# Rotary softmax sums inverted by small matmuls, identity matmuls moved to the output bank, and a replanned order of work

## The chip, the cores and the metric

One Trainium2 chip, all 8 of its cores. Every core runs the same program on its own inputs, with no communication between cores. The metric is the device time of the slowest core in microseconds (us), the median over runs. Before the change it is 723.35 us (three runs, 721.0 to 723.89).

A core has a matmul engine (PE; its weight loads are listed as PEld), a vector engine (DVE), a scalar engine for functions and copies (ACT, ScalarE), GpSimd (POOL) and SyncE (SP), which here only issues DMAs. Each executes its own instructions strictly in order and waits on semaphores for the others. Matmul results go to PSUM, which has 8 banks of 512 float columns by 128 partitions.

## The reference

The input `x` is [2, 2048, 256] in float32. Four residual blocks follow each other; each normalizes its input first (`ln`).

```python
x = x + attention_a(ln(x))   # 8 heads of 128, keys/values from 2 latent groups of 32, causal
x = x + ffn(ln(x))           # 256 -> 704 -> 256, silu gate, inputs and weights rounded blockwise to 4-bit floats
x = x + attention_b(ln(x))   # 16 heads of 16, one shared key/value head, rotary positions, biases, causal
x = x + ffn(ln(x))
```

Both attentions are softmax attentions over all earlier tokens:

```python
att = softmax(where(causal, q @ k.T * scale, -inf)); out = att @ v; out = out @ Wo (+ bo)
```

The 4-bit rounding takes, for each block of 16 numbers, the largest absolute value over 6 as scale, divides, rounds to the grid 0, 0.5, 1, 1.5, 2, 3, 4, 6 and multiplies back.

## The kernel before

Four cores share one batch element. Each core computes the first attention ("latent") and the first feed-forward for all 2048 tokens of its batch element, in 4 chunks of 512 tokens (16 tiles of 128), and of the second attention ("own", "rotary" in tile names) and the second feed-forward only its own quarter, 4 tiles of 128 rows, one in each chunk. The chunks are taken in the order 0, 1, 3, 2.

**An attention unit.** In the latent half a unit is one group of four heads in one chunk (8 units), in the rotary half one chunk with all heads of the core's own rows (4 units, `u`). For each unit the kernel first finds the row maxima: a `piece` is one matmul of queries against up to 512 keys into one of three slot banks (`ps_slot`, or the sums bank `ps_sums` in the rotary half), and DVE reduces it (`latent_piece_max` L1548 and L1552, `rotary_piece_max` L2304 and L2306). PE turns the maxima (`turn`), DVE splits them into high and low parts, and SP loads these as two more rows of the query stack (`load_max`). Then `scores` matmuls go into three scores banks, ScalarE exponentiates them into `probs` (L1402, L2055), and `values` multiplies them with the value tiles into the one output bank `ps_out` (L1285, L1953), in column tiles: four head groups write 32 partitions each. A unit's pieces of the last chunk, with all its keys, can start only when the keys of every chunk up to it are stacked; since chunk 2 is projected last, unit 2 (chunk 3) waits for chunk 2.

**Dividing by the sums, rotary half.** The value tiles carry a column of ones, so row 16 of each group of 32 partitions of `ps_out` holds the softmax sums. After a unit's last `values`, ScalarE copies `ps_out` to `rotary_out` (`keep`, L2125). SP gathers the four sum rows into a [128, 16] tile (`gather`, 4 DMAs, L1797), DVE takes the reciprocal (`invert`, L2333), SP writes it to DRAM (`write`, L1802) and reads it back four times, each spread over 32 partitions (`spread`, 4 DMAs, L1812), and GpSimd multiplies (`divide`, L2220). Only then PE may project the unit's rows (`proj`, L1975). The latent half divides in the same manner; that is not changed.

**A feed-forward tile.** 16 tiles `t` of the first feed-forward and 4 of the second (`t` 16 to 19, one for each rotary unit). Each is a long chain: `proj` (PE) and its addition to the residual (DVE, L2339), statistics (DVE), `tile_rstd` (POOL, L2225), `tile_shift` (DVE), `center` (ACT, L2145), eight DVE jobs that quantize the row and a scaling on POOL (L2232), `turn_xq` (PE), `products` with gate and up weights (PE, L1997), silu (ACT), product (DVE), eight jobs to quantize the 704 hidden values (DVE, L2369 to L2383), scaling (POOL, L2239), `turn_h` (PE, L2008), `down` (PE, L2016), addition to the residual (DVE, L2409).

**Between the halves.** When all four latent tiles of a chunk are done, the rotary half normalizes it: statistics on DVE, `own_rstd` on GpSimd (L2186), `own_shift` on DVE, the normalization on ScalarE (L2042), `turn_x` (PE, L1846), `query` (PE, L1857 and L1861) and `key` (PE, L1870 and L1873), rotary products and splitting, `turn_k` and `turn_q` into the stacks. After the last tile SP also copies the core's own rows into `x_own` (`own_rows`, L1783), and GpSimd adds the output bias to them (`own_bo`, L2215).

**The order.** Nobody writes the order of instructions by hand. `plan_latent`, `plan_own` and `tile` list some thousands of jobs, each with an engine, an assumed length in ns, the jobs it follows, whether it takes a PSUM bank (`holds`), and for DMAs how long after its issue the data land (`lands`). `Plan.run` simulates all engines greedily: among jobs that can start within 100 ns of the earliest, it takes the one with the longest tail of work behind it; `LEAN` adds a bonus in ns to the rank of a kind of job. `Plan.LAG` is the assumed hand-over time between two engines. The resulting order is fixed at build time, and each engine executes its part in that order whatever the real times are.

**Identity matmuls.** TensorE's clock is granted at two levels, and the kernel fills planned gaps of PE with matmuls of an identity matrix that nobody reads. `Plan.keep_warm` walks PE's planned jobs: where a gap is over 300 ns and PE was used less than 0.62 of the stretch before, it puts 0.85 of the gap, counted from the moment when the target bank is free, in units of 230 ns, at least one. `Banks.keep_warm` (L853) emits them into the bank which the job is about to fill, hence behind the wait for that bank (`free_slot`).

## Time and profile before

| | us |
|---|---|
| median of 3 runs | 723.35 |
| profiled execution, own time | 720.5 |
| its span on the slowest core (core 6), first to last instruction | 718.7 |
| spans of the cores 0 to 7 | 715.6, 718.2, 709.1, 716.2, 714.5, 717.8, 718.7, 710.2 |
| mean granted TensorE clock of the cores 0 to 7 | 0.979, 0.974, 0.988, 0.979, 0.981, 0.976, 0.974, 0.988 |
| busy on core 6: PE, DVE, ACT, POOL | 687.2, 571.2, 381.1, 284.1 |

The page shows one execution on its slowest core. [...] "Idle" before an instruction names what its engine waited for.

### The profile page before, as it was taken

To read this page: it belongs to the slowest core of one execution; us is meant where nothing else is said; L and a number is where in the kernel's file an instruction comes from. 1 tells how busy PE (TensorE), PEld (TensorE's weight loads), DVE (VectorE), ACT (ScalarE), POOL (GpSimd) and SP (SyncE) were. 2 spreads that over 40 slices of the span, in tenths; PEclk is the share of its full clock that TensorE was granted. 3 is DMA by queue.
4 is the path that set the end of the run, shared out by engine and by line. 5 is a ranking of instruction groups with operands and counts; after the bars stand their busy time and mean duration, and the time that the engine had idled before them with its cause. 6 is when DMAs were issued, how large, how long until landed. Compare 5 with 4: busy or idle time off the path is not lost.

```text
span 718.7 us, 13234 instructions; the slowest of 8 cores (709.1 to 718.7 us)
## 1 busy us (share of the span) xinstructions
PE 687.2 (96%) x4085; PEld 394.9 (55%) x4085; DVE 571.2 (79%) x1416; ACT 381.1 (53%) x775; POOL 284.1 (40%) x307
## 2 busy tenths in 40 slices
PE   8998999999999999999899999999879999999997
PEld 4555645545545545456576887878534333344654
DVE  2367898999897998968998999999848999826533
ACT  3442535633546755748777553535535607769611
POOL 5321028643966866865666533432221001002020
PEclk9997899999999999999999999999969999999999
DMA  8682040031000000000000120000100000000000
GB/s 239 147 191 76 1 106 18 2 76 42 5 1 3 17 1 2 17 2 1 16 0 1 33 58 1 1 1 1 31 0 3 16 2 15 2 16 1 20 20 7
DMA packets 22301, 21.48 MB, mean 30 GB/s; under 512 B 8634, under 2 KB 16828, under 8 KB 22204
## 3 DMA queue, kind: packets, MB, share of 16 engines
q1 hardware_dynamic: 20988, 18.28, 10.0%
q0 software_dynamic: 768, 1.57, 0.9%
q10 hardware_dynamic: 480, 0.79, 0.5%
q8 instruction: 37, 0.61, 0.4%
q14 instruction: 28, 0.23, 0.1%
HBM read 11.29 MB, written 0.62 MB: 17 GB/s over the span
## 4 chain that ended last, share of the span: by engine, by line
PE 68%; DVE 16%; issue 8%; ACT 4%; DMA 2%; POOL 1%; SPq 0%; POOLq 0%; ACTq 0%; DVEq 0%
PE ps_slot L1215 10%; PE ps_scores L1261 9%; PE ps_out L1285 7%; PE ps_out L1953 4%; PE ps_slot L1997 4%; PE ps_scores L1933 3%; PE ps_slot L1907 3%; PE ps_sums L1308 3%; DVE latent_piece_max L1548 2%; PE ps_slot L2016 2%; PE ps_scores L1997 2%; ACT probs L2055 2%; PE ps_scores L1185 2%; DMA x_tok<-in_x 1%; PE ps_slot L1971 1%
## 5 line engine op out<-in xcount | busy, mean ns | idle before, releaser
L1402 ACT ACTIVATE probs<-ps_scores 128x512 f32<-128x512 f32 (+1 forms) x320 | 150.4, 543 | 119.4 <-PE ps_scores L1261 52.5
L1487 POOL TENSOR_TENSOR latent_both<-probs 128x512 f32<-128x512 f32 (+2 forms) x144 | 161.9, 1142 | 66.8 <-ACT probs L1402 57.0
L1548 DVE TENSOR_REDUCE latent_piece_max<-ps_slot 128x1 f32<-128x512 f32 x192 | 120.3, 681 | 14.0 <-PE ps_slot L1215 13.3
L1215 PE MATMUL ps_slot<-latent_k_stack,latent_q_stack 96*128 96x512 f32 (+3 forms) x320 | 118.4, 422 | 1.6 <-DVE latent_piece_max L1552 0.8
L1261 PE MATMUL ps_scores<-latent_q_stack,latent_k_stack 98*128 98x512 f32 (+1 forms) x320 | 110.6, 403 | 1.4 <-ACT probs L1402 1.1
L2055 ACT ACTIVATE probs<-ps_scores 128x512 f32<-128x512 f32 (+3 forms) x160 | 73.8, 555 | 50.4 <-PE ps_scores L1933 30.6
L1215 PEld LDWEIGHTS ps_slot<-latent_k_stack,latent_q_stack 96*128 96x128 f32 x320 | 57.6, 194 | 49.2 <-DVE latent_piece_max L1548 18.0
L1261 PEld LDWEIGHTS ps_scores<-latent_q_stack,latent_k_stack 98*128 98x128 f32 x320 | 61.8, 197 | 19.5 <-ACT probs L1402 10.2
L1552 DVE CUSTOM_DVE_ANT_0 ps_slot<-ps_slot,future_q 128x128 f32<-128x128 f32 (+3 forms) x128 | 60.0, 514 | 14.5 <-PE ps_slot L1215 13.9
L1285 PE MATMUL ps_out<-probs,latent_v_tiles 128*32 128x512 f32 (+3 forms) x640 | 67.4, 539 | 0.0
L2239 POOL TENSOR_TENSOR rotary_quantized<-rotary_h_work,rotary_h_scale 128x704 f32<-128x704 f32 x20 | 28.9, 1446 | 76.7 <-DVE rotary_h_work L2383 76.7
L1933 PE MATMUL ps_scores<-rotary_q_stack,rotary_k_stack 98*128 98x512 bf16 (+3 forms) x160 | 50.0, 354 | 1.5 <-ACT rotary_q_stack L2076 0.6
L1907 PE MATMUL ps_slot<-rotary_k_stack,rotary_q_stack 96*128 96x512 bf16 x121 | 44.2, 390 | 3.8 <-DVE rotary_piece_max L2304 3.7
L2304 DVE TENSOR_REDUCE rotary_piece_max<-ps_slot 128x1 f32<-128x512 f32 x72 | 45.3, 675 | 0.5 <-PE ps_slot L1907 0.4
L2383 DVE SCALAR_TENSOR_TENSOR rotary_h_work<-rotary_h_bits,rotary_h_work 128x704 f32<-128x704 f32 x40 | 35.5, 887 | 3.7 <-ACT rotary_h_bits L2150 3.3
L2016 PE MATMUL ps_slot<-w_down_T,rotary_hidden_T 128*128 128x256 f32 x144 | 35.1, 396 | 1.7 <-ACT rotary_hidden_T L2095 1.7
L2306 DVE CUSTOM_DVE_ANT_0 ps_slot<-ps_slot,future_own 128x512 f32<-128x512 f32 x49 | 33.4, 717 | 3.6 <-PE ps_slot L1907 3.6
L1953 PE MATMUL ps_out<-probs,rotary_v_tiles 128*32 128x512 f32 (+3 forms) x320 | 35.0, 557 | 0.0
L2225 POOL TENSOR_TENSOR tile_rstd<-tile_spread,minus_half 128x1 f32<-128x1 f32 x20 | 12.2, 612 | 56.8 <-DVE tile_spread L2353 55.7
L1285 PEld LDWEIGHTS ps_out<-probs,latent_v_tiles 128*32 128x32 f32 x640 | 16.8, 110 | 30.1 <-issue 24.5
L1308 PE MATMUL ps_sums<-latent_both,ones 128*32 128x512 f32 (+2 forms) x288 | 33.1, 531 | 0.0
L2016 PEld LDWEIGHTS ps_slot<-w_down_T,rotary_hidden_T 128*128 128x128 f32 x144 | 28.1, 198 | 6.4 <-issue 1.7
(304 smaller groups left out, 1249.2 us busy)
## 6 DMA issues: line engine op xcount, KB each, us to landing
latent_q_stack<-w_gate_up_T_high SPq DMA_DIRECT2D x28, 128.0 KB, 2.4
x_tok<-in_x SPq DMA_DIRECT2D x4, 512.0 KB, 9.4
latent_q_stack<-w_gate_up_T_low SPq DMA_DIRECT2D x14, 128.0 KB, 2.4
latent_inverse_all<-latent_inverse SPq DMA_DIRECT2D x28, 64.0 KB, 2.0
latent_k_stack<-latent_k_part POOLq DMA_DIRECT2D x24, 64.0 KB, 3.8
raw_gu<-in_w_gu SPq DMA_DIRECT2D x1, 1408.0 KB, 12.7
probs<-in_wqT_a SPq DMA_DIRECT2D x1, 1024.0 KB, 9.1
probs<-in_wo_a SPq DMA_DIRECT2D x1, 1024.0 KB, 8.6
```

What stands on the lines that cost most here:

```text
L1215: nc.tensor.matmul(out[:, 0:w], stacks.q[0:MROW, u % att.ring, row * P:(row + 1) * P], stacks.k[0:MROW, g % att.kv_groups, c * CH:c * CH + ...
L1261: last = nc.tensor.matmul(out[:, off:], stacks.k[:, g % att.kv_groups, n * P:(n + 1) * P], stacks.q[:, u % att.ring, bank * CH + off:(bank ...
L1285: last = nc.tensor.matmul(ps_o[32 * h:32 * h + 32, off:], stacks.v[:, n, vg:vg + 32], probs[:, s % att.probs_slots, h, off:], start=n == 0 ...
L1402: nc.scalar.activation(probs[:, s % att.probs_slots, bank, off:], ps_s[number % SCORE_BANKS][:, off:], ACT.Exp, scale=att.scale).then_inc( ...
L1487: nc.gpsimd.tensor_tensor(both[:, a % SUM_BUFFERS, bank, off:], probs[:, 2 * pair % att.probs_slots, bank, off:], probs[:, (2 * pair + 1) ...
L1548: nc.vector.reduce_max(piece_max[:, u, row, c:c + 1], scored, AX_X).then_inc(slot_read, 1)
L1552: nc.vector.tensor_tensor_reduce(out=scored, in0=scored, in1=kept["future_q"][:, CH - w:CH], scale=1.0, scalar=3 * NEG, op0=ALU.add, op1=A ...
L1907: nc.tensor.matmul(out[:, 0:w], stacks.q[0:MROW, own_chunk, row * P:(row + 1) * P], stacks.k[0:MROW, 0, c * CH:c * CH + w], start=True, st ...
L1933: last = nc.tensor.matmul(out[:, :, off:], stacks.k[:, 0, n * P:(n + 1) * P], att.heads_of(stacks.q[:, units[u][1], bank * CH:(bank + 1) * ...
L1953: last = nc.tensor.matmul(att.heads_of(ps_o[32 * h:32 * h + 32, :], off), stacks.v[:, n, 0:32], att.heads_of(probs[:, s % att.probs_slots, ...
L2016: last = nc.tensor.matmul(out[:, 0:D], hidden_t[:, c, :], w_down[:, c, :], start=c == 0, stop=c == HB - 1)
L2055: nc.scalar.activation(att.heads_of(probs[:, s % att.probs_slots, bank], off), att.heads_of(ps_s[number % SCORE_BANKS][:], off), ACT.Exp, ...
```

## The change

1. **Rotary sums.** The jobs `gather`, `write`, `spread` and the GpSimd `divide` of the four rotary units go, with their tiles and semaphores. `turn_sums` (PE) multiplies `rotary_out`, as weights, with four columns of the identity, four times, so that the sums stand transposed in 16 columns of a slot bank; DVE takes the reciprocal from there; `inverse` (PE) multiplies each such column, broadcast to 32 weight columns, with the identity, 16 times, which spreads the inverses over the partitions in a slot bank; DVE multiplies `rotary_out` with that bank. `proj` of the unit waits for this. The last unit of the latent half still uses its own DMAs.
2. **Identity matmuls.** For PE jobs that start before the first latent `values` job, they are emitted ahead of the waits, into the output bank, which nothing uses until then, and their count starts when PE is free (`spare`). Everywhere, a gap over 700 ns is now filled whatever the use of the stretch before.
3. **Lengths.** Many assumed lengths and hand-over times in the plan are set to other values, `own_rows` gets a landing time.
4. **Ranks.** `LEAN` gets other values throughout.

```diff
 LEAN = {
-    "latent": {"exp": -500, "from_piece": 15000, "high_w": 15000, "round": -4000, "scores": -500, "sums": -500, "turn_gu": 15000, "values": -8000},
-    "own": {"exp": 1000, "from_turn_k": -8000, "keep": 4000, "key": -1000, "piece": -2000, "query": 1000, "scores": 15000, "shift": 4000, "stats": 8000, "turn_h": 4000, "x_high": -4000},
+    "latent": {"add": 8250, "from_piece": 14550, "keep": 15350, "piece": -2000, "query": 20000, "round": 1800, "stack": -17150, "sums": -1000, "turn": -5800, "turn_gu": 1000, "values": -8600},
+    "own": {"down": -500, "from_down": 19900, "from_inverse": -15400, "from_key": 2200, "from_proj": 22500, "from_query": -4250, "key": -1100, "moments": 76850, "piece": 1600, "scores": 11000, "shift": -4500, "spread_eps": 10400, "turn": 17100, "turn_h": 5450, "turn_sums": 14050, "turn_tables": -600, "turn_xq": -4000, "values": 3450},
 }
...
-    LAG = {("PE", "DVE"): 290, ("PE", "ACT"): 200, ("ACT", "PE"): 220, ("DVE", "PE"): 230, ("DVE", "DVE"): 110,
-           ("ACT", "ACT"): 110, ("PE", "PE"): 0}
+    LAG = {("PE", "DVE"): 190, ("PE", "ACT"): 190, ("ACT", "PE"): 170, ("DVE", "PE"): 230, ("DVE", "DVE"): 110,
+           ("ACT", "ACT"): 110, ("PE", "PE"): 0, ("DVE", "ACT"): 120, ("ACT", "DVE"): 136, ("POOL", "DVE"): 75, ("POOL", "PE"): 95,
+           ("POOL", "ACT"): 75, ("ACT", "POOL"): 180, ("DVE", "POOL"): 160}
...
+        first = self.starts["latent", "values", 0]
...
-            if key in self.open_at:
-                at = max(free, self.open_at[key])
+            spare = start < begins < first
+            if spare or key in self.open_at:
+                at = free if spare else max(free, self.open_at[key])
                 used = sum(max(0.0, min(e, begins) - max(b, begins - window)) for b, e in busy[-60:])
                 count = int(0.85 * (begins - at - 100) / column)
-                if used < share * window and begins - free > 300:
-                    count = min(max(count, 1), int(window * 3 / column))
+                if begins - free > 300 and (used < share * window or begins - free > 700):
+                    count = min(max(count, 0 if spare else 1), int(window * 3 / column))
                     self.warm[key] = count
+                    if spare:
+                        self.spare.add(key)
...
-            p.job("gather", "SP", ("gather", u), 2450, [("keep", u)], lands=2400)
-            p.job("invert", "DVE", ("invert", u), 200, [("gather", u)])
-            p.job("gather", "SP", ("write", u), 350, [("invert", u)], lands=2200)
-            p.job("gather", "SP", ("spread", u), 1750, [("write", u)], lands=2200)
-            p.job("divide", "POOL", ("divide", u), 1300, [("spread", u)], port=True)
-
-    p.job("own", "SP", ("own_rows",), 2500, [("from", "down", t) for t in range(TILES)] + over)
-    p.job("own_bo", "POOL", ("own_bo",), 1800, [("own_rows",)], port=True)
+            p.job("divide", "PE", ("turn_sums", u), 500, [("keep", u)], holds=True)
+            p.job("divide", "DVE", ("from", "turn_sums", u), 250, [("turn_sums", u)] + earlier("inverse", u - 2), frees=("turn_sums", u))
+            p.job("divide", "PE", ("inverse", u), 900, [("from", "turn_sums", u)], holds=True)
+            p.job("divide", "DVE", ("from", "inverse", u), 600, [("inverse", u)], frees=("inverse", u))
+
+    p.job("own", "SP", ("own_rows",), 2600, [("from", "down", t) for t in range(TILES)] + over, lands=2400)
+    p.job("own_bo", "POOL", ("own_bo",), 2300, [("own_rows",)], port=True)
...
     def free_slot(self, pe, key, ident16):
 
+        self.warm_spare(key, ident16)
         if self.schedule.prior[key] is not None:
             self.wait_freed(pe, self.schedule.prior[key])
-        self.keep_warm(key, self.slot(key), ident16)
+        self.warm_own(key, self.slot(key), ident16)
         return self.slot(key)
...
+        def turn_sums(op):
+            u = op[1]
+            out = free_slot(op)
+            pe.wait_ge(out_kept, u + 1)
+            for n in range(CH // P):
+                last = nc.tensor.matmul(out[:, n * GH:(n + 1) * GH], o_t[:, u, n * P:(n + 1) * P], ident[:, dim::32], start=True, stop=True)
+            last.then_inc(slot_filled, 1)
+
+        def inverse(op):
+            u = op[1]
+            out = free_slot(op)
+            wait_freed(pe, ("turn_sums", u))
+            for n in range(CH // P):
+                for h in range(GH):
+                    by_row = inverse_turned[u % 2][:, n * GH + h:n * GH + h + 1].to_broadcast([P, 32])
+                    last = nc.tensor.matmul(out[32 * h:32 * h + 32, n * P:(n + 1) * P], by_row, ident[:], start=True, stop=True)
+            last.then_inc(slot_filled, 1)
...
-            nc.vector.reciprocal(inverse_sq[u % 2][:], sums_sq[u % 2][:]).then_inc(inverse_ready, 1)
+            nc.vector.reciprocal(inverse_turned[u % 2][:], slot(("turn_sums", u))[:, 0:GH * CH // P]).then_inc(slot_read, 1)
+
+        def divide(u):
+            wait_filled(dve, ("inverse", u))
+            nc.vector.tensor_tensor(o_t[:, u], o_t[:, u], slot(("inverse", u))[:], ALU.mult).then_inc(slot_read, 1)
```

Of the assumed lengths (ns), those spoken of below: `center` 400 to 510, `turn` 60 to 320, `key` of the rotary half 2000 to 2330, its `query` 2600 to 3600, its `normalize` 1400 to 1990, its `norm` 2400 to 1900, `tile_rstd` 600 to 515.

## Rows read from the trace of the kernel before

**Rows 1.** The page: busy time of PE, and the chain that ended last by engine

```profile
PE 687.2 (96%) x4085; PEld 394.9 (55%) x4085; DVE 571.2 (79%) x1416; ACT 381.1 (53%) x775; POOL 284.1 (40%) x307
PE 68%; DVE 16%; issue 8%; ACT 4%; DMA 2%; POOL 1%; SPq 0%; POOLq 0%; ACTq 0%; DVEq 0%
```

**Rows 2.** Spans and granted clocks of three cores

```profile
core 2: 709.1 us, clock 0.988
...
core 6: 718.7 us, clock 0.974
core 7: 710.2 us, clock 0.988
```

**Rows 3.** Stretches of core 6: length; busy per engine (count); PE clock; DMA share; GB/s

```profile
64.00:76.00 12.00, 12.00 (x44) 7.62 (x47) 7.69 (x23) 5.63 (x13) 0.00 (x0) 0.50 0.01 3
342.00:504.00 162.00, 157.35 (x939) 120.54 (x937) 155.54 (x395) 95.92 (x186) 74.95 (x81) 1.00 0.06 13
...
526.00:539.00 13.00, 12.61 (x47) 5.04 (x46) 6.47 (x17) 5.23 (x13) 0.72 (x1) 0.54 0.00 0
541.00:590.00 49.00, 48.05 (x277) 16.93 (x274) 47.34 (x109) 21.59 (x48) 3.46 (x6) 1.00 0.03 7
594.00:674.00 80.00, 78.46 (x483) 33.19 (x482) 52.04 (x121) 63.22 (x131) 8.43 (x10) 0.98 0.03 8
```

**Rows 4.** The same view of core 2, for the same work as 64 to 76

```profile
62.00:69.00 7.00, 6.74 (x44) 4.53 (x45) 6.33 (x22) 4.75 (x12) 0.00 (x0) 1.00 0.01 2
```

**Rows 5.** Chain in time (start, length): two rows of core 6, one of core 2

```profile
27.01 1.00 PE ps_scores L1164 x16
...
75.90 0.99 PE ps_out L1285
...
69.04 1.64 PE ps_out L1285 x16
```

**Rows 6.** Timeline of core 6 at 63: start, length, instruction, [idle before <- releaser]

```profile
63.13 0.68 DVE L1541 TENSOR_TENSOR w_gate_up_T_low<-ps_scores,w_gate_up_T_high 128x512 fp32r<-128x512 f32 x1
...
63.87 0.61 PE L853 MATMUL ps_scores<-ident 128*128 128x512 bf16 x1 [1.87 <-DVE w_gate_up_T_low L1541]
```

**Rows 7.** Timeline of core 6, 508 to 595, the turn to the last rotary chunk

```profile
508.68 1.99 PE L1873 MATMUL ps_scores<-rotary_wkv,rotary_xn_T 128*128 128x48 f32 x16
...
518.42 0.17 DVE L2257 TENSOR_SCALAR own_spread<-own_moments 128x4 f32<-128x4 f32 x1
...
521.28 2.34 POOL L2215 TENSOR_TENSOR x_own<-x_own,rotary_bo 128x1024 f32<-128x1024 f32 x1 [6.10 <-DMA x_own<-x_tok]
...
523.58 1.02 POOL L2186 TENSOR_TENSOR own_rstd<-own_spread,minus_half 128x4 f32<-128x4 f32 x1
...
524.83 2.07 ACT L2042 ACTIVATE rotary_xn<-x_tok,own_shift,own_rstd 128x256 f32<-128x256 f32 x4 [3.39 <-DVE own_shift L2266]
...
525.46 1.21 PE L1907 MATMUL ps_slot<-rotary_k_stack,rotary_q_stack 96*128 96x512 bf16 x2 [3.48 <-DVE rotary_piece_max L2304]
...
532.74 3.64 PE L1861 MATMUL ps_slot<-rotary_wq,rotary_xn_T 128*32 128x512 f32 x16
...
594.96 5.99 ACT L2055 ACTIVATE probs<-ps_scores 128x512 f32<-128x512 f32 x12 [16.58 <-PE ps_scores L1933]
```

**Rows 8.** Timeline of core 6 from 674 to the end

```profile
674.20 0.60 ACT L2125 ACTIVATE rotary_out<-ps_out 128x512 f32<-128x512 f32 x1 [1.70 <-PE ps_out L1953]
...
676.60 2.75 PE L2016 MATMUL ps_slot<-w_down_T,rotary_hidden_T 128*128 128x256 f32 x12
...
678.81 0.24 DVE L2333 RECIPROCAL rotary_inverse_sq<-rotary_sums_sq 128x16 f32<-128x16 f32 x1
...
686.35 1.27 POOL L2220 TENSOR_TENSOR rotary_out<-rotary_out,rotary_inverse 128x512 f32<-128x512 f32 x1
...
687.77 1.97 PE L1975 MATMUL ps_slot<-rotary_wo,rotary_out 128*128 128x256 f32 x8 [0.44 <-ACT rotary_hidden_T L2095]
...
711.57 4.51 PE L2016 MATMUL ps_slot<-w_down_T,rotary_hidden_T 128*128 128x256 f32 x12 [0.83 <-ACT rotary_hidden_T L2095]
```

119 lines of the change are left out of this document (50 added, 69 removed).

## The prediction

> **What bounds the kernel now.** I read the page first: TensorE (PE) is busy 96% of the span and carries 68% of the chain that ended last, VectorE (DVE) 16%, and 8% is "issue" [rows 1]. An average of that kind hides three stages with different limits, so next I took the spans of the cores. Cores 2 and 7 end at 709.1 and 710.2 us with a mean granted clock of 0.988, the slowest, core 6, at 718.7 with 0.974 [rows 2]. All cores run one program, so that 9.6 us is no work.
>
> The windows say where it is. Core 6 ran 64 to 76 us at a granted clock of 0.50 (the 1.2 GHz level); core 2 did the same work in 62 to 69 at 1.00 (2.4 GHz) [rows 3, 4]. The chains of the two cores agree: the first probability-times-value group starts at 75.90 on core 6 and at 69.04 on core 2, 6.9 us apart [rows 5]. Before core 6 lost its clock, PE stood for 1.87 us until DVE had read a scores bank at 63.13 + 0.68, and only then came the one identity matmul planned for that wait (L853) [rows 6]. The identity matmuls were planned from the moment the target bank is free, so they could not fill a wait for that very bank.
>
> The second weak stage is the turn from the last latent-side tile to the last rotary chunk. Its variance is there at 518.42 + 0.17, but GpSimd's `own_rstd` starts only at 523.58: in its queue stands the addition of the bias to `x_own`, which waits until 521.28 for its DMA and takes 2.34 [rows 7]. PE then stands 3.48 us and runs 526 to 539 at 0.54, where the 16 records of the query projection take 3.64 [rows 3, 7]. Nothing later covers this: from 541 to 590 DVE is busy 47.3 of 49 us, with row maxima, and ScalarE sits idle 16.58 us until the third unit's maxima are done and its scores come [rows 3, 7].
>
> The third is the end. The last unit's output is copied at 674.20 + 0.60. Four DMAs gather its sums, DVE inverts them at 678.81, a DMA writes and four more spread them, and GpSimd multiplies at 686.35; the output projection begins at 687.77 [rows 8]. From there the last tile is one serial chain through its down projection at 711.57, which takes 4.51 [rows 8].
>
> **The change, part by part.** Durations are those of the profiled run, whose own time is 720.5 (span 718.7 and 1.8 around it); the median shown is 723.35, 2.85 above it.
>
> *Rotary sums by matmul.* Per unit nine DMAs, a DVE reciprocal of 0.24 and a GpSimd product of 1.27 [rows 8] go; PE gets `turn_sums` and `inverse`, DVE keeps the reciprocal and gets the product. `turn_sums` is 4 float matmuls, 8 records, with a full 128-column weight load and 4 moving columns. The nearest row, the key projection, has 16 such loads with 48 moving columns in 1.99 [rows 7], so 8 are 1.0; the 8 records of the output projection with 256 columns, 1.97 [rows 8], are the upper bound, and half of the first, 0.5, the lower, as only a twelfth of its columns move. `inverse` is 16 matmuls, 32 records, 32 weight columns and 128 moving ones. 16 records of 256 columns take 1.00 by the chain [rows 5], so 2.0 above, half of it (half the columns) below; I take 1.4. The product reads 128x512 from PSUM: 0.68, as the row with that shape [rows 6]. Removed SP work is worth nothing by itself; SP is not waited for elsewhere.
>
> At the end the new chain is 674.80 + 1.0 + 0.24 + 1.4 + 0.68 + about 0.4 for four hand-overs = 678.5, 9.2 earlier than 687.77. Not all is kept. PE has down projections of other tiles to do, one at 676.60 of 2.75 [rows 8] and a second, and DVE quantizes another tile meanwhile. The new jobs and the last tile's first steps share with these: I give back 2.2 (most of one such projection) and take 7.0. Ends: 3.7 (both projections go first) and 11.0 (all 9.2, and the last down projection at 2.75 instead of 4.51).
>
> The other three units cost. Units 0 and 1 close while DVE is full, so two products, 1.4, PE's part hidden behind DVE. Unit 2 closes in 594 to 674, where PE is busy 78.5 of 80 and DVE 52.0 [rows 3]: 2.4 of PE. Together 3.8 lost (1.5 to 7).
>
> [...]
>
> *Identity matmuls in the output bank.* Until the first `values` job, they are issued ahead of the waits and counted from the moment PE is free. The 1.87 us wait takes some 6 of about 0.25 each instead of 1 behind it [rows 6]. This costs nothing while the planned gap is there (0.85 of it is filled); where it is not, 0.25 each. I expect 5.5 of the 6.9 us back on the late cores. Ends: -2 (eight of them in front of real work) and 8.5, not more, because core 7 at 710.2 [rows 2] had no such loss.
>
> *Lengths and landings.* `own_rows` now lands 2.4 us after issue and `own_bo` takes 2.3, so the planner, which takes the job that can begin soonest, should put `own_rstd` (input ready at 518.6) ahead of `own_bo` (ready near 521.3). Then it starts up to 4.8 us earlier. ScalarE may be in exponentials at that time, so I count its normalization, now at 524.83, 3.4 to 4.7 earlier [rows 7]. If the 3.5 us stand of PE shrinks with it, the clock stays up and 13 us at 0.54 give back up to 13 x 0.46 = 6, of which the query records alone are 1.8. Ends 3.4 and 4.7 + 5 = 9.7; I take 7.0, nearer the upper.
>
> *New ranks.* From 342 to 504 the clock is full, PE is busy 157.4 and DVE 155.5 of 162 [rows 3]: a better order has little to win and a worse one can lose. I take 0, from -5 to +5.
>
> **Sum.** 7.0 + 5.5 + 7.0 - 3.8 = 15.7. The profiled run would go from 720.5 to 704.8, the median, if it lies above it by the same 2.85, to 707.7. Part of that scatter may be the early clock itself, which goes; I say 706.
>
> **Rivals.**
> R1, the early clock still falls. For: core 2 runs the same instructions with the same waits on DVE and kept its clock, so it is not that stand alone; the pieces before it wait for DVE one by one, and for gaps planned at 0.3 to 0.37 us the new rule gives no identity matmul where the old gave one. Against: the wait that is now filled is the last long one ahead of the fall. 706 + 5.5 = 711.5. [...]
> R2, the middle clock still falls. The order is mended, but PE still stands for the normalization, which needs 2 us and the transposes behind it. Against: most of the stand is GpSimd's queue. 706 + 4.5 = 710.5.
> R3, all three mend fully and the new order helps: 15.7 becomes 25 to 28. About 695.
> R4, the other side: the new order starves DVE between 342 and 504. The ranks lift the tiles' short DVE jobs (`from_proj`, `moments`, `from_down`) by 10 to 77 us over pieces; DVE executes in order, so each such job that is planned a little before its input arrives stops all pieces behind it. For: where the order ties DVE to PE, as from 594 to 674, it is busy 52 of 80 us. Against: the lengths are nearer to the trace now (`own_bo` takes 2.34, was said to be 1.8 and is now 2.3; `center` and the hand-overs likewise). Each point of DVE's share there is 1.6 us; from 10 points on the gain is gone, at 14 the time is 728.
> [...]
>
> **Chances.** Forecast 0.48 (its own range 700 to 710.5), R1 0.17, R2 0.12, R3 0.10, R4 0.10, R5 0.03. No change means within 0.5%, 719.7 to 727.0, about what a measurement can tell. R1, R2 and R5 together, or a mild R4, fall there: 0.06; most of R4 is beyond: 0.08; faster 0.86. R3 sets the low end, 693; leaving out R4, the high end is 719.
>
> **What would show it.** Right: six cores at a granted clock of 1.00 between 18 and 80 and their spans within 2 us of cores 2 and 7; `own_rstd` ahead of the `x_own` addition and no stretch at 0.5 after 515; the last `rotary_wo` projection 3 to 4 us after the last copy of the output instead of 13; `inverse` at 1 to 2 us. Wrong: a half-clock stretch in a new place, DVE's share under 90% between 342 and 504, or PE identity matmuls that end later than the input they wait for.

## The result

The kernel after takes 695.55 us (median of 4 runs, 694.04 to 696.22), the kernel before 723.62 in the same call (721.00 to 724.33): ratio 0.9628, 95% interval 0.9600 to 0.9656, that is 26.9 us. The prediction was 706.0 with a range of 693 to 719. The measured time lies in that range, but outside the forecast's own 700 to 710.5. In some executions of six of the kernels here cores show a lower clock and take longer (at the most 795.47 us, one die at a mean clock of 0.81, with the new lengths alone, whose other figures are 716.11 to 725.22); they are left out of every figure, 2 of the 4 with the bias addition moved among them. The profiled run of the kernel after took 696.22, its span 694.4. The page and the spans:

```profile
PE 673.9 (97%) x4197; PEld 397.1 (57%) x4197; DVE 564.5 (81%) x1420; ACT 378.2 (54%) x773; POOL 277.7 (40%) x303
PE 80%; DVE 11%; issue 5%; ACT 3%; POOL 0%; POOLq 0%; ACTq 0%; DVEq 0%
```

```profile
core 3: 681.2 us, clock 1.000
core 4: 694.4 us, clock 0.983
```

Two cores now keep the full clock up to the last microseconds, which none did before [rows 2]. Undisturbed, the program ends at 681; the metric, the slowest core, is 13 above that. In the profiled run it is one core that lost its clock early. The other three timed runs have their slowest cores at 694.2, 692.2 and 693.3 and their fastest at 680.8 to 682.1, and in each of them three or four cores end above 688 with a mean clock of 0.983 to 0.988. By that clock three or four cores usually lose what one loses in the profile; there is no trace of those runs to show where.

Where the slowest core loses is a stretch of core 4 in the windows (columns as in [rows 3]); the other windows are for the places that the prediction named:

```profile
62.50:82.00 19.50, 19.50 (x78) 13.15 (x82) 12.36 (x34) 6.96 (x16) 0.00 (x0) 0.50 0.01 2
344.00:506.00 162.00, 159.88 (x953) 122.25 (x952) 152.73 (x387) 91.96 (x180) 73.88 (x79) 1.00 0.06 13
516.00:519.00 3.00, 2.82 (x12) 2.15 (x12) 3.00 (x10) 1.85 (x4) 0.40 (x2) 0.50 0.00 0
602.00:654.00 52.00, 51.72 (x435) 25.87 (x431) 27.68 (x78) 38.84 (x83) 3.54 (x6) 1.00 0.01 2
```

The first answers the first of [rows 3]: the early half clock is still there on this core, now 19.5 us long. What the two levels mean in speed shows on core 2, whose identity matmuls of 512 columns start every 0.427 us at a granted 0.50 (from 20.3 us on) and every 0.216 at 1.00. That is 1.20 and 2.37 columns per ns, and it is what the runs show of the prediction's 1.2 and 2.4 GHz. The 13 us at 0.54 in the middle have become 3 on this core (7 at half clock on cores 1 and 6, 3 on core 5, none on the others), and the stretch before that is as full as it was. The core's timeline shows PE just ahead of the early fall:

```profile
57.74 1.03 PE L1231 MATMUL ps_slot<-latent_k_stack,latent_q_stack 96*128 96x512 f32 x2
62.38 0.77 PE L1278 MATMUL ps_scores<-latent_q_stack,latent_k_stack 98*128 98x512 f32 x1 [3.61 <-issue]
```

PE stood 3.61 us in front of the first latent scores. These need unit 0's row maxima in the query stack. SyncE issues their DMAs (L1138) right behind the feed-forward weights (L995, L996; 1408 and 704 KB):

```profile
47.88 0.59 SPq L995 DMA_DIRECT2D raw_gu<-in_w_gu  x1
48.51 1.20 SPq L996 DMA_DIRECT2D raw_down<-in_w_down  x1
50.00 2.62 SPq L1138 DMA_DIRECT2D latent_q_stack<-latent_max_part  x2
```

On core 3 the weights were issued at 45.69 and 47.06, and the same scores began at 58.55 with no stand. The weights landed 13.3 us after their last issue on core 4, 9.5 on core 3. The DMA list of the same two cores, for issues between 49 and 53.5 us (median from issue to landing; core 4 first), shows the maxima themselves late:

```profile
latent_q_stack<-latent_max_part SPq DMA_DIRECT2D x2, 8.0 KB, 10.1
```

```profile
latent_q_stack<-latent_max_part SPq DMA_DIRECT2D x2, 8.0 KB, 6.5
```

All sixteen of these DMAs on core 4 have a median of 1.8. So PE stood for the maxima. That it was the weights that held them up is a supposition so far, which an experiment below tests.

The end of core 4, which answers [rows 8]:

```profile
654.79 0.60 ACT L2136 ACTIVATE rotary_out<-ps_out 128x512 f32<-128x512 f32 x1 [1.71 <-PE ps_out L1942]
...
656.15 0.95 PE L1953 MATMUL ps_slot<-ident,rotary_out 128*128 128x4 f32 x8
657.13 0.26 DVE L2339 RECIPROCAL rotary_inverse_turned<-ps_slot 128x16 f32<-128x16 f32 x1 [2.82 <-PE ps_slot L1953]
...
658.17 1.08 PE L1965 MATMUL ps_slot<-ident,rotary_inverse_turned 128*32 128x128 f32 x32
659.32 0.69 DVE L2343 TENSOR_TENSOR rotary_out<-rotary_out,ps_slot 128x512 f32<-128x512 f32 x1 [0.49 <-PE ps_slot L1965]
...
660.52 1.99 PE L1986 MATMUL ps_slot<-rotary_wo,rotary_out 128*128 128x256 f32 x8 [0.25 <-ACT rotary_hidden_T L2106]
...
688.97 2.86 PE L2027 MATMUL ps_slot<-w_down_T,rotary_hidden_T 128*128 128x256 f32 x12 [0.31 <-ACT rotary_hidden_T L2106]
```

The last output projection starts 5.1 us after the output copy has ended, before it was 13.0 (674.80 to 687.77). From the projection to the end it is 33.9 us instead of 30.9.

Next, landmarks of cores at full clock, each the start of the last instruction of a kind, in the kernel before and after (the core of before loses 1.7 us to half clock at 498 and some 7 behind 519):

| kernel, core | first latent values | last latent exponential | last own turn_x | last row-max piece | last own exponential | end |
|---|---|---|---|---|---|---|
| before, 2 | 69.0 | 387.9 | 522.2 | 619.8 | 664.3 | 709.1 |
| after, 3 | 68.4 | 379.6 | 505.5 | 596.5 | 639.6 | 681.2 |
| after is earlier by | 0.6 | 8.3 | 16.7 | 23.3 | 24.7 | 27.9 |

Of 27.9 us, 16.7 are won before the last chunk's `turn_x`, where at most 3 of them can be the clock's. The own rows' landing, which the prediction had under the middle turn, accounts for 4.5 of these (517.7 instead of 522.2 in the second table below). For the other 12 the prediction had nothing.

### The profile page after: what moved, and what is told of

The parts are those of the page before. It is cut to its first block, busy times and chain, and to the rows that moved or that the text cites. A ratio compares the mean times of both kernels' runs of the same rounds, so it can differ in the third digit from the quotient of the medians.

```text
span 694.4 us, 13430 instructions; the slowest of 8 cores (681.2 to 694.4 us)
## 1 busy us (share of the span) xinstructions
PE 673.9 (97%) x4197; PEld 397.1 (57%) x4197; DVE 564.5 (81%) x1420; ACT 378.2 (54%) x773; POOL 277.7 (40%) x303
## 3 DMA queue, kind: packets, MB, share of 16 engines
q0 software_dynamic: 768, 1.57, 0.9%
## 4 chain that ended last, share of the span: by engine, by line
PE 80%; DVE 11%; issue 5%; ACT 3%; POOL 0%; POOLq 0%; ACTq 0%; DVEq 0%
PE ps_slot L1231 11%; PE ps_scores L1278 11%; PE ps_out L1302 8%; PE ps_slot L2008 6%; PE ps_out L1942 4%; PE ps_scores L1922 4%; PE ps_sums L1325 4%; PE ps_slot L1896 3%; PE ps_slot L2027 3%; PE ps_scores L2008 2%; PE ps_out L857 2%; DVE rotary_piece_max L2310 2%; PE ps_scores L2027 2%; PE ps_scores L1201 1%; PE ps_scores L1281 1%
## 5 line engine op out<-in xcount | busy, mean ns | idle before, releaser
L1504 POOL TENSOR_TENSOR latent_both<-probs 128x512 f32<-128x512 f32 (+2 forms) x144 | 160.0, 1135 | 76.6 <-ACT probs L1419 56.9
L1231 PE MATMUL ps_slot<-latent_k_stack,latent_q_stack 96*128 96x512 f32 (+3 forms) x320 | 122.8, 427 | 1.1 <-DVE latent_piece_max L1565 0.6
L1278 PE MATMUL ps_scores<-latent_q_stack,latent_k_stack 98*128 98x512 f32 (+1 forms) x320 | 116.6, 408 | 4.0 <-issue 3.6
L1231 PEld LDWEIGHTS ps_slot<-latent_k_stack,latent_q_stack 96*128 96x128 f32 x320 | 59.4, 195 | 42.2 <-DVE latent_piece_max L1565 17.4
L1278 PEld LDWEIGHTS ps_scores<-latent_q_stack,latent_k_stack 98*128 98x128 f32 x320 | 62.3, 197 | 29.2 <-ACT probs L1419 18.1
L1922 PE MATMUL ps_scores<-rotary_q_stack,rotary_k_stack 98*128 98x512 bf16 (+3 forms) x160 | 48.1, 349 | 0.4
L2161 ACT ACTIVATE rotary_h_bits<-rotary_h_bits,lift 128x704 f32<-128x704 f32 x20 | 17.7, 886 | 34.3 <-DVE rotary_h_bits L2389 34.2
L2027 PE MATMUL ps_slot<-w_down_T,rotary_hidden_T 128*128 128x256 f32 x144 | 33.4, 382 | 0.3 <-ACT rotary_hidden_T L2106 0.3
L1942 PE MATMUL ps_out<-probs,rotary_v_tiles 128*32 128x512 f32 (+3 forms) x320 | 33.4, 534 | 0.0
```

Of the source, the lines that this page charges most:

```text
L1231: nc.tensor.matmul(out[:, 0:w], stacks.q[0:MROW, u % att.ring, row * P:(row + 1) * P], stacks.k[0:MROW, g % att.kv_groups, c * CH:c * CH + ...
L1278: last = nc.tensor.matmul(out[:, off:], stacks.k[:, g % att.kv_groups, n * P:(n + 1) * P], stacks.q[:, u % att.ring, bank * CH + off:(bank ...
L1504: nc.gpsimd.tensor_tensor(both[:, a % SUM_BUFFERS, bank, off:], probs[:, 2 * pair % att.probs_slots, bank, off:], probs[:, (2 * pair + 1) ...
L1922: last = nc.tensor.matmul(out[:, :, off:], stacks.k[:, 0, n * P:(n + 1) * P], att.heads_of(stacks.q[:, units[u][1], bank * CH:(bank + 1) * ...
L1942: last = nc.tensor.matmul(att.heads_of(ps_o[32 * h:32 * h + 32, :], off), stacks.v[:, n, 0:32], att.heads_of(probs[:, s % att.probs_slots, ...
L2027: last = nc.tensor.matmul(out[:, 0:D], hidden_t[:, c, :], w_down[:, c, :], start=c == 0, stop=c == HB - 1)
```

## Experiments

Four kernels are the kernel before with one part of the change, four the kernel after with one part undone, and four try the slowest core's losses. "Worth" is the difference of the ratios times 722 us. An undisturbed core is one that loses at most 2 us to half clock (some 3.4 us spent there) before the end of its row maxima. The new ranks alone on the kernel before were not run.

### One part on the kernel before

The lengths alone (jobs, latencies between engines, own rows), with the old ranks:

```diff
-    LAG = {("PE", "DVE"): 290, ("PE", "ACT"): 200, ("ACT", "PE"): 220, ("DVE", "PE"): 230, ("DVE", "DVE"): 110,
+    LAG = {("PE", "DVE"): 190, ("PE", "ACT"): 190, ("ACT", "PE"): 170, ("DVE", "PE"): 230, ("DVE", "DVE"): 110,
...
-        p.job("scale_w", "POOL", ("scale_w", n), 900, [("round", n, 7)], port=True)
+        p.job("scale_w", "POOL", ("scale_w", n), 745, [("round", n, 7)], port=True)
```

> The kernel before with one part of the change: the lengths of jobs, the latencies between engines and the landing of the own rows as traced; ranks as before, sums by DMA, identity matmuls as before. Theory A (order hardly matters apart from the own rows): own_rstd comes ahead of the x_own addition, the middle turn gains 3 to 7 us, the rest within 3 us: 715 to 721 us. Rival B (lengths and ranks are a pair, searched together): the old ranks don't fit the new lengths and the time is the same or worse, 722 to 732 us. Rival C (the lengths alone give the gain of the new order): 8 to 15 us gained, 708 to 715 us.

Measured: ratio 1.0007 (0.9973 to 1.0040), worth nothing; rival B at its mild end, although the own rows' landing, worth 8 us by itself (next), is among these edits. If the two add up, the rest of the lengths cost about 8 with the old ranks. Undisturbed core 4 had its last latent exponential at 412.5 and ended at 710.4; its run, at 716.11, is the fastest of this kernel, the others took 722.5 to 725.2.

The own rows' landing alone:

```diff
-    p.job("own", "SP", ("own_rows",), 2500, [("from", "down", t) for t in range(TILES)] + over)
-    p.job("own_bo", "POOL", ("own_bo",), 1800, [("own_rows",)], port=True)
+    p.job("own", "SP", ("own_rows",), 2600, [("from", "down", t) for t in range(TILES)] + over, lands=2400)
+    p.job("own_bo", "POOL", ("own_bo",), 2300, [("own_rows",)], port=True)
```

> The kernel before with one edit: the load of the core's own rows is planned with its landing of 2400 ns and the addition after it with 2300 ns, nothing else. Theory A (GpSimd stood in front of own_rstd and this alone let the middle clock fall): the middle turn gains 3.4 to 7 us, 716 to 720 us. Rival B (the clock falls there for another reason, the stand of the turn itself): 0 to 2 us gained, 721.5 to 724 us.

Measured: 0.9889 (0.9855 to 0.9922), 8.0 us gained, theory A and a little more. Timeline of core 6:

```profile
512.38 1.02 POOL L2186 TENSOR_TENSOR own_rstd<-own_spread,minus_half 128x4 f32<-128x4 f32 x1 [3.48 <-DVE own_spread L2257]
...
514.19 2.06 ACT L2042 ACTIVATE rotary_xn<-x_tok,own_shift,own_rstd 128x256 f32<-128x256 f32 x4
514.40 2.35 POOL L2215 TENSOR_TENSOR x_own<-x_own,rotary_bo 128x1024 f32<-128x1024 f32 x1 [1.00 <-DMA x_own<-x_tok]
```

GpSimd does `own_rstd` ahead of the addition, and the half clock after 515, 13 us long in [rows 3], is gone on all eight cores; the early one is still there on five.

The identity matmuls alone:

```diff
+            spare = start < begins < first
+            if spare or key in self.open_at:
+                at = free if spare else max(free, self.open_at[key])
...
+        self.warm_spare(key, ident16)
```

> The kernel before with one part of the change: identity matmuls into the unused output bank before the first values, and the rule that adds some in stands over 0.7 us. Theory A (the matmuls hold the early clock): six cores show 1.00 between 18 and 80 us and 4 to 6 us are gained, 717 to 719 us. Rival B (the early fall comes from one stand that the schedule doesn't see, since PE waits there for a transfer that lands later than planned): the slowest core still shows half clock between 60 and 80 us, and the time is within 2 us of before, 721 to 725 us.

Measured: 0.9861 (0.9824 to 0.9898), 10.0 us gained, more than either theory. No core shows half clock between 60 and 80. On core 0:

```profile
61.04 2.12 PE L857 MATMUL ps_out<-ident 128*128 128x512 bf16 x9
63.18 0.50 PE L1278 MATMUL ps_scores<-latent_q_stack,latent_k_stack 98*128 98x512 f32 x1
```

With the old order the planner sees the wait for the maxima and puts nine identity matmuls ahead of the first scores. The half clock in the middle is also shorter (1.7 us of loss on cores 0, 1 and 4, up to 6.8 on the others), which I had not expected. The edit also carries the second rule, which fills every stand over 0.7 us; no run takes the two rules apart.

The matmul sums alone:

```diff
-            p.job("gather", "SP", ("gather", u), 2450, [("keep", u)], lands=2400)
...
-            p.job("divide", "POOL", ("divide", u), 1300, [("spread", u)], port=True)
+            p.job("divide", "PE", ("turn_sums", u), 500, [("keep", u)], holds=True)
...
+            p.job("divide", "PE", ("inverse", u), 900, [("from", "turn_sums", u)], holds=True)
+            p.job("divide", "DVE", ("from", "inverse", u), 600, [("inverse", u)], frees=("inverse", u))
```

> The kernel before with one part of the change: the rotary sums turned, inverted and spread by small matmuls instead of DMAs; ranks, lengths of the other jobs, latencies and identity matmuls as before. Theory A (the tail was held by the DMA chain): the last projection starts 4 to 7 us after its unit's output copy instead of 13, and 3 to 7 us are gained, about 717 to 720 us. Rival B (the gain in the kernel after comes from the new order, not from this part): the tail's own projection comes early but units 0 to 2 and a changed order give it back, 722 to 726 us.

Measured: 0.9973 (0.9955 to 0.9990), 1.9 us gained, less than theory A's 3 to 7 and more than rival B has. On core 0 the last projection starts 6.9 us after the start of the last output copy (13.6 on core 2 of before), and the end comes 31.9 after it (29.2 before): 6.7 won, 2.7 given back. The time from the last row-max piece to that copy is 50.1 us instead of 46.6: 3.5 lost to the added jobs and the order, which also has room for rival B.

### One part undone in the kernel after

The ranks (the line of the latent half; that of the own half likewise):

```diff
-    "latent": {"add": 8250, "from_piece": 14550, "keep": 15350, "piece": -2000, "query": 20000, "round": 1800, "stack": -17150, "sums": -1000, "turn": -5800, "turn_gu": 1000, "values": -8600},
+    "latent": {"exp": -500, "from_piece": 15000, "high_w": 15000, "round": -4000, "scores": -500, "sums": -500, "turn_gu": 15000, "values": -8000},
```

> The kernel after with the ranks of before. Theory A (the ranks searched anew with the lengths as traced are what shortened the latent stage and the stretch between 390 and 505 us by 12 to 16 us on undisturbed cores): those cores end at 693 to 700 instead of 681, and the time is 705 to 712 us. Rival B (lengths as traced alone do it, any ranks serve): undisturbed cores at 681 to 685, 694 to 698 us. Rival C (the new ranks undo what the other parts gave on the old ones): under 690 us.

Measured: 0.9897 (0.9862 to 0.9931). Without the new ranks 19.4 of the 26.9 us are gone; undisturbed core 7 ends at 703.4. Theory A, and more than it said.

The lengths, the edit of the first experiment turned round:

```diff
-        p.job("scale_w", "POOL", ("scale_w", n), 745, [("round", n, 7)], port=True)
+        p.job("scale_w", "POOL", ("scale_w", n), 900, [("round", n, 7)], port=True)
...
-    p.job("own_bo", "POOL", ("own_bo",), 2300, [("own_rows",)], port=True)
+    p.job("own_bo", "POOL", ("own_bo",), 1800, [("own_rows",)], port=True)
```

> The kernel after with the job lengths, latencies and the own rows' landing of before; the new ranks, the matmul sums and the identity matmuls stay. Theory A (ranks and lengths are a pair: the ranks were searched with these lengths, and fit no others): as with the old ranks on the new lengths, 710 to 720 us, undisturbed cores at 700 or later. Rival B (the ranks carry the gain whatever the lengths): undisturbed cores at 681 to 687, 694 to 700 us. Rival C (the lengths' edit of the own rows alone is missing, so only the middle turn is late): 699 to 706 us, with the latent stage as after and the loss behind 505 us.

Measured: 0.9775 (0.9735 to 0.9814), 10.6 us worse than after, undisturbed core 5 at 695.7, 14.5 late. The last latent exponential comes at 392.5, 12.9 late: the latent stage suffers, so it is not C alone. But C's part is in it. On core 5 the variance of the last chunk is ready at 506.46, and `own_rstd` again stands behind the addition:

```profile
506.29 0.17 DVE L2262 TENSOR_SCALAR own_spread<-own_moments 128x4 f32<-128x4 f32 x1
...
509.18 2.34 POOL L2225 TENSOR_TENSOR x_own<-x_own,rotary_bo 128x1024 f32<-128x1024 f32 x1 [6.88 <-DMA x_own<-x_tok]
511.49 1.02 POOL L2196 TENSOR_TENSOR own_rstd<-own_spread,minus_half 128x4 f32<-128x4 f32 x1
```

That is 5.0 us for the own rows' landing; `own_spread` itself is 8.7 late (497.58 on core 3 of after).

The sums:

```diff
-            p.job("divide", "PE", ("inverse", u), 900, [("from", "turn_sums", u)], holds=True)
...
+            p.job("gather", "SP", ("write", u), 350, [("invert", u)], lands=2200)
```

> The kernel after with the rotary sums by DMA as before; its ranks, lengths and identity matmuls are those of the change. Theory A (the matmuls shorten the tail by the DMA chain's 8 us, of which 3 to 4 are given back by the tiles behind it): the last projection starts 14 to 16 us after the last output copy instead of 7.4, and the end comes 2 to 5 us later, 697.5 to 701 us. Rival B (they are worth more there, since the shorter exponent stage leaves the tail more exposed): 702 to 708 us. Rival C (the ranks are searched for the matmul sums and without them the whole order suffers, the latent stage too): over 705 us with undisturbed cores already late at 505 us.

Measured: 0.9805 (0.9759 to 0.9851), 12.8 us worse, rival B's time. Until the last row-max piece undisturbed core 6 lies within 2.5 us of the kernel after; then its last exponential comes 10.2 late, and its end 12.3. So C falls. B's reason does not hold either: from the last output copy to the end it takes 2.8 us more, and 7.0 are lost ahead of that copy, behind the last row-max piece. In that stretch ScalarE switches its function tables six times and in the kernel after twice, at 1.28 us each; the planner made another order, and no run takes these switches away by themselves.

The identity matmuls:

```diff
-        self.warm_spare(key, ident16)
...
-            spare = start < begins < first
```

> The kernel after without the identity matmuls in the unused bank and without the rule for stands over 0.7 us; order, lengths, ranks and sums as after. Theory A (they hold the early clock, and the part is worth there what it was worth alone on the kernel before, about 10 us): six or more cores show half clock between 60 and 80 us again, 702 to 707 us. Rival B (the new order has already taken away most stands, so little is left for them to hold): 695 to 699 us, with undisturbed cores at 681 to 683.

Measured: 0.9653 (0.9629 to 0.9676), 1.8 us worse, rival B: the part that is worth 10.0 on the kernel before is worth 1.8 here, or nothing, as the interval overlaps that of the kernel after (0.9600 to 0.9656).

The landmarks again, of undisturbed cores:

| kernel, core | last latent exponential | last own turn_x | last row-max piece | last own exponential | end |
|---|---|---|---|---|---|
| before + own rows, 4 | 388.1 | 517.7 | 611.8 | 656.3 | 702.8 |
| before + lengths, 4 | 412.5 | 519.4 | 613.9 | 665.1 | 710.4 |
| after, old ranks, 7 | 412.0 | 518.9 | 614.8 | 661.5 | 703.4 |
| after, old lengths, 5 | 392.5 | 519.0 | 609.5 | 654.0 | 695.7 |
| after, DMA sums, 6 | 379.5 | 506.4 | 599.0 | 649.8 | 693.5 |
| after, 3 | 379.6 | 505.5 | 596.5 | 639.6 | 681.2 |

`turn_x` is finished at 506 only where new ranks and new lengths are together; with either alone it is 519. These two 519 have different reasons. `own_spread`, the last step of VectorE before the own rows' landing matters, ends at 514.2 with the old ranks on the new lengths (core 7), 506.5 with the new ranks on the old lengths (core 5), 497.8 with both (core 3), and 512.8 in the kernel before (core 2). So the new ranks win some 6 us there without the new lengths (up to 1.7 of it the clock's), the new lengths nothing without the new ranks, and both together 15. The ranks and lengths are the 12 us that the prediction lacked, and more than half of it needs both. The windows from the first scores to the last `turn_x`, of the kernel after with old ranks and of the kernel after (core 7 and core 3):

```profile
62.00:519.00 457.00, 447.06 (x2815) 275.28 (x2814) 412.48 (x1007) 261.71 (x523) 241.35 (x236) 1.00 0.08 17
```

```profile
59.00:505.50 446.50, 441.10 (x2806) 275.94 (x2805) 408.05 (x1015) 252.42 (x515) 239.61 (x237) 1.00 0.08 18
```

DVE is 90 and 91% busy, and PE shows work for 98 and 99%, so the rows do not say that DVE is the limit. Of the 10.5 us between the windows, 6.1 are idle time of DVE (44.5 to 38.45) and 4.4 busy time. The waits of DVE behind 380, again old ranks first (columns: who <- whom, total us, times, longest):

```profile
DVE x_tok L2419 <- PE ps_slot L2027: 2.7, 4, 1.0
DVE rotary_h_source L2415 <- ACT rotary_h_gate L2097: 1.9, 2, 1.0
DVE x_tok L2419 <- PE ps_scores L2027: 1.9, 2, 1.0
DVE rotary_x_peak L2379 <- ACT rotary_x_source L2156: 1.7, 3, 0.7
```

```profile
DVE x_tok L2419 <- PE ps_scores L2027: 1.2, 2, 0.8
DVE rotary_max_part L2330 <- PE ps_slot L1904: 0.9, 1, 0.9
```

With the old ranks on the new lengths DVE stands there for the tiles' chains, with other work behind it; 8.2 us in the four rows shown; with the new ranks such waits are 1.7 in all. ScalarE also switches its function tables 26 times with the old ranks and 18 with the new, at 1.28 us each (20 in the kernel before, 22 with the DMA sums, 28 with the new lengths alone); 18 and 12 of them lie before the last latent exponential. The two kernels whose last latent exponential is latest, at 412, are the two with the most switches. ScalarE is not the busiest engine, and no run takes the switches away by themselves, so how much of the gain they carry, and how the new order wins the rest, stays open.

### The slowest core

The weights behind the maxima in SyncE's order:

```diff
+    plan.order.remove(("latent", "load_weights"))
+    plan.order.insert(plan.order.index(("latent", "load_max", 0)) + 1, ("latent", "load_weights"))
```

> The kernel after with one edit: on SyncE the load of the feed-forward weights stands behind the load of unit 0's row maxima instead of ahead of it. Theory A (the slowest core's 12 us over the others come from PE's stand of 3.6 us at the first latent scores, which waits for the maxima behind 2.1 MB of weights, and from the clock that falls after it): no core stands over 1.5 us there, none shows half clock between 58 and 84 us, the slowest core ends at 683 to 686 and the time is 684 to 688 us. Rival B (the weights then come too late for the rounding on VectorE): the first values no later, but the latent stage ends 2 us or more later on every core, 695 us or more. Rival C (the maxima are late for another reason): one core still falls, 694 to 696 us.

Measured: 0.9604 (0.9578 to 0.9631), 1.7 us better, which is within the noise (its interval overlaps that of the kernel after), and five cores still fall to half clock between 64 and 84. The stand ahead of the first scores is gone on all eight cores: on core 1 they start at 59.11. A new one has come, on DVE:

```profile
65.78 0.52 DVE L1611 TENSOR_REDUCE latent_round_peak<-raw_gu 128x22 f32<-128x352 f32 x1 [3.42 <-DMA raw_down<-in_w_down]
```

VectorE has reached the rounding of the weights, which now land later; PE stands 2.98 us behind it. The five cores that fall are the five on which PE has a stand of 1.1 to 3.5 us between 63 and 71; on the other three it is 0.7 at most. The weights' transfer was the cause of the first stand, theory A's step, and the edit moved the stand, which is B's mechanism at another price.

The stand filled instead:

```diff
+    first = ("latent", "scores", *plan.banks["latent"][0])
+    plan.warm[first] = plan.warm.get(first, 0) + 12
+    plan.spare.add(first)
```

> The kernel after with one edit: 12 more identity matmuls into the output bank directly ahead of the first latent scores (2.6 us of TensorE at full clock), every load where it was. Theory A (it is the empty stand that lets the clock fall, and a filled one doesn't): no half clock between 58 and 84 us on any core, the slowest core gains 6 to 10 us of its 12 while the undisturbed cores lose up to 2.6 us: 685 to 690 us. Rival B (the late transfer itself is what costs): the slowest core still ends 10 us behind the others, 694 to 698 us.

Measured: 690.67 us, 0.9577 (0.9544 to 0.9610), theory A's mechanism and just above its range. No core has half clock between 58 and 84:

```profile
58.66 2.76 PE L860 MATMUL ps_out<-ident 128*128 128x512 bf16 x12
61.07 0.58 PE L1281 MATMUL ps_scores<-latent_q_stack,latent_k_stack 98*128 98x512 f32 x1
```

Undisturbed cores pay 2 to 3 us for it (683.2 and 684.2). The fall behind 505 is still there and longer: five cores have it, four of them for 10.2 us at half clock, among them the slowest core, 3, at 692.2. In the order of the kernel after the planner sees no gap there and puts none in; with the old order it put nine. So the identity matmuls held the early clock on all eight cores in the first experiment with them, and only on some in the kernel after.

The third edit goes at the fall behind 500. In the kernel after, core 3, GpSimd and VectorE:

```profile
497.82 1.02 POOL L2197 TENSOR_TENSOR own_rstd<-own_spread,minus_half 128x4 f32<-128x4 f32 x1 [9.24 <-DVE own_spread L2263]
499.89 2.34 POOL L2226 TENSOR_TENSOR x_own<-x_own,rotary_bo 128x1024 f32<-128x1024 f32 x1 [1.04 <-DMA x_own<-x_tok]
...
501.25 1.00 DVE L2272 SCALAR_TENSOR_TENSOR own_shift<-own_moments,own_rstd 128x4 f32<-128x4 f32 x1
```

`own_rstd` is ahead of the addition, as predicted. But `own_shift`, 0.15 us elsewhere, takes 1.00 and ends at 502.25, just when the addition ends (499.89 + 2.34 = 502.23). The addition is moved behind the first own output copy:

```diff
+    plan.order.remove(("own", "own_bo"))
+    plan.order.insert(plan.order.index(("own", "keep", 0)) + 1, ("own", "own_bo"))
```

> The kernel after with one edit: GpSimd's addition of the bias to the core's own rows (2.3 us) stands behind the first own output copy instead of between own_rstd and the sum of the next query parts. Theory A (own_shift on VectorE is held for 0.9 to 1.7 us until that addition ends, PE stands 1.7 us for it, and this is the stand after which five or six cores fall to half clock between 501 and 519 us): own_shift takes 0.15 us, PE stands under 1.0 us there, no core falls, undisturbed cores end 0 to 2 us earlier, and the time is 692.5 to 694.5 us, still set by the core that falls between 60 and 84. Rival B (own_shift is long for another reason): it still takes 1 us or more and the time is 695 to 696.

Measured: 692.35 and 694.98, ratio 0.9623 (0.9564 to 0.9682), too wide to tell it from the kernel after by the time. `own_shift` on core 1 (min, median, max of its four):

```profile
L2274 DVE SCALAR_TENSOR_TENSOR own_shift<-own_moments,own_rstd x4: 143/151/155, 411.7 to 501.0; 128x4 f32<-128x4 f32 x4
```

So VectorE waited for GpSimd's addition, and undisturbed cores end at 680.2, 1.0 earlier. The time is set by the early fall, as expected. But theory A also had no core fall behind 501, and three cores still do, for 3.4 us each: the stand is not what they fall for.

> The kernel after with both edits: 12 identity matmuls ahead of the first latent scores, and the addition to the own rows behind the first own output copy. Theory A (the two falls of the clock are separate, each caused by its own stand): no core falls at 60 to 84 or at 501 to 519, only the short fall at 18 to 26 of one or two cores is left, and the time is 685.5 to 688.5 us. Rival B (a fall comes wherever a stand over 1 us is left, and the next one takes its place): 689 to 691 us.

Measured: 687.89 us (687.40 to 688.12), 0.9542 (0.9509 to 0.9575). Its interval overlaps that of the fill alone (0.9544 to 0.9610), and its highest run is below that one's lowest, 689.84. Its slowest core is at 685.6. The stand of up to 1.9 us in front of the row-max pieces is gone, yet six cores still lose 1.7 to 3.4 us to half clock behind 501 (up to 5.1 with the fill alone); on core 1 no stand of the 10 us ahead is over 0.21. Theory A has the time and the early fall. The later fall it put down to that stand, and there it is refuted: without the stand the fall is shorter and on one core more. It is the best version here, 33.3 us below the kernel before in its call (721.20).

## Why the prediction held in its range and was wrong in its parts

**The early identity matmuls (+5.5, -2 to 8.5): right where the clock held, wrong for the metric.** In the profiled run seven of eight cores now run 26 to 80 at 1.00 and start their values at 68.0 to 72.4, where six cores of before started at 75.8 to 77.3. But the slowest core starts them at 79.4, later than any of before, and by their clock three or four cores were like it in each of the other runs. My sentence "the wait that is now filled is the last long one ahead of the fall" is the step that failed here. I filled the 1.87 us wait of [rows 6] in the old order; in the new order another wait, 3.6 us for the maxima's DMA, has no planned gap and so nothing in it. R1 named the event, at 711.5; the reason it gave (short idles between the pieces) is not the one found, since 12 matmuls in one stand end it. With the one stand filled no core falls there, so the short idles alone do not do it.

**The middle turn (+7.0, 3.4 to 9.7): right.** Alone on the kernel before it measured 8.0; in the kernel after it was not undone by itself, and the 5.0 us stand of `own_rstd` with the old lengths is the nearest row. `own_rstd` went ahead, and the 13 us at 0.54 became 7 or less at half clock. Missed: the addition, once behind `own_rstd`, sits beside `own_shift`, and VectorE waits for it, 0.8 to 0.9 us in the kernel after and up to 1.8 with the fill. What `own_shift` took was 0.98 to 1.99 beside the addition in these two kernels and 0.15 with the addition moved, while the row maxima beside the same addition kept their 0.68. What in the two operations makes the difference, no run shows.

**The tail (+7.0, 3.7 to 11.0): mechanism right, size high.** The projection comes 7.8 us earlier after the copy (9.2 said, before the share given back), and 2.9 of it are lost again on a longer way to the end (2.2 said): 4.9. `turn_sums` took 0.95 (1.0 said), `inverse` 1.08 (1.4), the product 0.69 (0.68); the copy to `turn_sums` took 0.76 and from the product to the projection 0.51, where I had 0.4 for all four hand-overs. The four float matmuls of `turn_sums` showed as 8 records and the 16 of `inverse` as 32, as counted, and those 32 took little more than the lower end given for them, 1.0. The single records show why. In the last output projection (128 weight columns, 256 moving ones) they start every 0.216 us behind the first. In `inverse` the four column tiles start within 0.02 us of each other, and such rounds follow every 0.109 behind the first, half of 0.216 for half the columns. The 16 records of [rows 5] are four such rounds of 256 columns, 0.216 to 0.24 apart. So in these two the four column tiles run beside each other and the time goes by the columns. The 32 loads of `inverse`, recorded at 0.105 to 0.110 each, would be some 3.5 one after another and do not show in the 1.08.

**Units 0 to 2 (-3.8, -1.5 to -7): right with the old ranks, wrong with the new.** Alone the sums cost 3.5 us between the last piece and the last copy. In the new order they save there: 7.0 us against the DMA sums, which were planned in another order. I priced the added work and put nothing for what the jobs do to the order.

**New ranks and lengths (0, -5 to +5): this is the largest step that failed.** "A better order has little to win", I wrote, from PE 157.4 and DVE 155.5 busy of 162. The shares were read rightly, and DVE kept 94% there (R4 is refuted). But the share says only how densely work is packed, not where that work stands; the last latent exponential moved from 387.9 to 379.6 and to 412 with the old ranks on the new lengths. The pair is worth 12 us by 506; the ranks undone cost 19.4, the lengths undone 10.6, own rows' landing included. By which waits the new order wins them is not shown. R3 (about 695, a chance of 0.10) has the measured time, though not its condition, as the early clock did not fully mend.

The sum 15.7 against 26.9: early +5.5 became about nothing for the slowest core, middle 7.0 about 8, tail 7.0 less 3.8 about 5, and the order, taken as 0, the remaining 14 or so, which is what is left over and not a measurement. The parts do not add up one by one. The three that were added alone give 1.9 + 10.0 - 0.5 = 11.4, without the ranks, and undone singly the four cost 1.8 + 19.4 + 10.6 + 12.8 = 44.6. That 706 and 695.55 lie so near is in part luck: the early term was about 5 too high for the slowest core, and the order's, at nothing, about 14 too low.

Of the signs named, "six cores at 1.00 between 18 and 80" came out as five, as two were at half clock for 6.8 us between 18 and 26 and one from 62 on; "the last projection 3 to 4 us after the copy" as 5.1; "no stretch at 0.5 after 515" failed on the slowest core (3 us at 516). Of the signs of being wrong one came, a half-clock stretch in a new place: behind 501, on three cores. `own_rstd`, `inverse` and DVE's share came out as said.

## What to carry over

In a kernel whose order comes from a planner, job lengths and ranks act together (lengths alone won nothing here, and 10.6 us under the new ranks): try them together, and give a new order its own term with a wide range, however full the engines look. A busy share of 94% bounds the idle time in that window, not what a new order can take from the way to the end. Where the time is that of the slowest core, read a core with full clock and the slowest apart, find the stand ahead of the fall, and fill it with matmuls whether or not the planner saw a gap (twelve, 2.76 us, removed the early fall here); and give an operation of GpSimd that nobody waits for a place where no short step of VectorE that PE waits for stands beside it (`own_shift` took 1.00 beside the addition and 0.15 with it moved).

## What was not expected of the hardware

- A 3.6 us stand of PE for the maxima (8 KB per DMA) behind weights of 1408 and 704 KB came with 19.5 us of half clock on its core, some 10 us lost; twelve identity matmuls (2.76 us) in its place cost the undisturbed cores 2 to 3 and removed the fall on all eight cores in the profile. Shorter stands at the same place are on the border: with the bias addition moved, a core with a stand of 1.58 kept its clock, and cores with 1.41, 1.57 and 1.67 lost it for 17.1 us.
- A 128x4 operation of VectorE took 0.98 to 1.99 us instead of 0.15 beside a 2.34 us addition of GpSimd, and ended 0.02 us behind it on all eight cores.
- Float records of four column tiles start within 0.02 us of each other, and a round of 128 columns follows every 0.109 us, though its four weight loads are recorded at 0.105 to 0.110 us each; 16 such records of 256 columns took 1.00 us.
- Six cores with both edits, and three with the addition moved, fall to half clock behind 501 with no stand of PE over 0.21 us in the 10 us ahead. Why these and not the others, under one program, no run here shows.
